# An adaLN transformer block with a rotation: MLP transposes in pairs of batches, the squaring branch and the diagonal sums moved, first MLP products ahead of the last head transposes

## The chip, the core and the metric

The kernel runs on one core of a Trainium2 chip. Five engines work side by side, each through its own queue in order: TensorE (PE; PEld is its weight load), VectorE (DVE), ScalarE (ACT), GpSimd (POOL) and SyncE (SP), which issues most DMAs. They wait for each other by semaphores. The metric is the device time of one execution in microseconds; lower is better. Three timed runs of the kernel before took 293.84, 294.99 and 295.67 us, median 294.99.

## The reference

`x` is 16 batches of 128 tokens with 144 channels, `cond` 16 rows of 144.

```
ada = silu(c) @ W_ada + b_ada                       # six groups of 144 columns
h = layernorm(x) * (1 + scale_msa) + shift_msa
x = x + gate_msa * attention(h)                     # 16 heads of 9, softmax over 128 tokens
h = layernorm(x) * (1 + scale_mlp) + shift_mlp
x = x + gate_mlp * (gelu(h @ W_fc1 + b_fc1) @ W_fc2 + b_fc2)     # 144 -> 576 -> 144

U = qr(P).Q                                         # 144 x 64
R = expm(A)                                         # per batch, A skew 64 x 64 from silu(cond) @ W.T + b
z = x @ U;  z_rot = z @ R
out = x + (z_rot - z) @ U.T
```

All data is float32. `expm` is a polynomial of a scaled matrix followed by squarings: four always, and up to twelve more if a norm asks for them.

## The kernel before, in words

Each engine's program is written out by hand in one order; nothing is scheduled by a tool. A loop over the 16 batches runs attention, with the steps of the elimination that makes U and of the matrix exponential placed between the parts of a batch. The change lies behind that loop, in the closing part (from about 213 us), and in the MLP that follows.

What the closing part does, with the names in the code:

- **The last heads.** `scores_T`, `exponentials`, `values`, `heads_back` (transposes of the head sums), `divided` (on VectorE), `normalized_T` (the last head transposes), `normalized_copied` (on ScalarE), `projection`, `gated` (VectorE), `added` (GpSimd) for batches 14 (`B - 2`) and 15 (`B - 1`).
- **MLP input.** `normalized_again(b)` on VectorE writes the normalized batch; `transposed_again(b)` on TensorE turns its 128 main channels and its 16 remaining channels (copied four times) into two 128 x 128 blocks of PSUM; `modulated_main` on ScalarE evacuates the first into `hT1q`, `modulated_rest` on VectorE the second into `hT2q`. Groups of four batches share a buffer; the code counts them as Q = 0 to 3 (batches 0 to 3 are group 0).
- **fc1 and fc2.** For a group, `fc1_last` makes the fifth part of the hidden units (64 of 576), `fc1_main(Q, k)` four passes over the main channels, `fc1_rest` the remainder pass over the other channels. Between the passes of group Q, the batches of group Q + 1 are transposed. `gelu` runs on ScalarE behind that, the small one (`k == FK`) first; its table is loaded once, ahead of the first. `fc2(b)` follows one group later, and `x2_made` on VectorE adds the result.
- **U and the products.** `U_parts(0)` transposes the elimination's result, `U_parts(1)` multiplies it with P transposed, `scaled_UT` scales it by factors that `scales_of_U` on GpSimd takes from sums of diagonals (`transposed_E` holds those sums on VectorE), `products` multiplies it with the rotations (16 matmuls), and `products_evacuated` writes `M_all`. `U_parts(2)` and `U_copied` bring U into another layout.
- **The squaring branch.** `more_squarings` on TensorE and on VectorE: each loads a flag into a register and branches; with these inputs the body of the branch is jumped over. VectorE then raises `s_R`, for which the products wait.
- **Statistics.** `statistics` and `variances` of batches 13 to 15 on VectorE feed `inverse_roots` on GpSimd, which the normalization of the last group needs.

The order across engines is set by counts: `m_xnT` counts transposed batches, `m_hT` and `m_h2` evacuated ones, `m_xn` two per normalized batch, `s_M` evacuated products.

## Time and profile before

| | |
|---|---|
| timed runs | 293.84, 294.99, 295.67 us (median 294.99) |
| the profiled execution's own time | 293.16 us |
| its span, first to last instruction | 291.40 us |
| TensorE busy | 255.2 us (88%) |
| VectorE, ScalarE, GpSimd busy | 195.3, 130.1, 109.8 us |
| mean granted clock of TensorE | 0.988 of full speed |

Times below are microseconds from the start of the span. Matmuls overlap their successors, so the time from one start to the next tells more than the duration shown. A figure in brackets is the time the engine stood idle before an instruction, with what ended it; "issue" stands where the trace shows no releaser. A float32 matmul of the code appears as two records.

### The profile page before, as it was taken

Reading aid. Unit: us, or ns where it says so; the run is one execution under the profiler, and the core shown is the slowest. Engines: PE = TensorE matmul, PEld = TensorE weight load, DVE = VectorE, ACT = ScalarE, POOL = GpSimd, SP = SyncE. Lnnn points to the kernel's source line nnn. Section 1 sums busy time; section 2 is a strip of 40 time slices with the busy share of each in tenths; the row PEclk is TensorE's granted clock in tenths of the full one; section 3 lists DMA queues with packets and bytes.
Section 4 is the critical chain, followed back from the end, with each engine's and each line's share of the span. In section 5 each row is a group of like instructions: output and inputs, shape, how many; then the busy total and the mean of one; then the engine's idle time right before and its main releaser. Section 6 shows DMA issues by size and latency. Waiting matters only on the chain.

```text
span 291.4 us, 8986 instructions
## 1 busy us (share of the span) xinstructions
PE 255.2 (88%) x3219; PEld 176.2 (60%) x3219; DVE 195.3 (67%) x772; ACT 130.1 (45%) x274; POOL 109.8 (38%) x300
## 2 busy tenths in 40 slices
PE   1798999998998898999979889898875599999994
PEld 1656364566666676667656566766653245675983
DVE  6437875988778868899866856666763755741642
ACT  2115355565564545556625456564352346142121
POOL 7612353454333343565432344241332188600000
PEclk9999999999999989999999999999999979999999
DMA  7947100000000000000000000000000000000014
GB/s 194 254 103 248 82 9 8 11 11 11 2 1 2 3 2 2 1 3 3 2 2 3 2 2 0 4 6 0 4 0 3 0 2 0 2 0 0 3 41 124
DMA packets 9605, 8.41 MB, mean 29 GB/s; under 512 B 1889, under 2 KB 9159, under 8 KB 9433
## 3 DMA queue, kind: packets, MB, share of 16 engines
q1 hardware_dynamic: 9204, 7.07, 8.8%
q10 hardware_dynamic: 356, 0.75, 1.0%
q8 instruction: 27, 0.44, 0.6%
q14 instruction: 18, 0.14, 0.2%
HBM read 6.37 MB, written 1.20 MB: 26 GB/s over the span
## 4 chain that ended last, share of the span: by engine, by line
PE 79%; DVE 9%; issue 7%; ACT 3%; ACTq 1%; DVEq 0%
PE banks L1351 7%; PE banks L1382 6%; PE banks L1394 6%; PE banks L1600 6%; PE banks L1346 5%; PE banks L1212 5%; PE banks L1584 5%; PE banks L1410 5%; PE banks L1455 5%; PE banks L1347 4%; PE banks L1431 2%; PE banks L1420 2%; PE banks L1590 2%; PE banks L1602 1%; PE banks L1432 1%
## 5 line engine op out<-in xcount | busy, mean ns | idle before, releaser
L419 POOL TENSOR_TENSOR shift<-rec,mhalf 64x1 f32<-64x1 f32 x63 | 34.5, 547 | 106.8 <-DVE rec L923 105.9
L983 DVE TENSOR_REDUCE qstk<-banks 128x8 f32<-128x1024 f32 x32 | 39.1, 1222 | 6.6 <-PE banks L1382 6.5
L560 ACT ACTIVATE E<-banks 128x1024 f32<-128x1024 f32 x32 | 32.8, 1025 | 6.3 <-PE banks L1394 5.9
L916 DVE TENSOR_SCALAR turned<-banks 128x1 f32<-128x1 f32 x64 | 9.8, 153 | 28.6 <-PE banks L1455 28.6
L1394 PEld LDWEIGHTS banks<-QM,KT 32*128 32x128 f32 x512 | 17.3, 185 | 14.9 <-issue 14.9
L1382 PE MATMUL banks<-KT,QT 32*128 32x128 f32 x512 | 23.5, 298 | 1.3 <-DVE wskT L742 0.9
L1394 PE MATMUL banks<-QM,KT 32*128 32x128 f32 x512 | 23.3, 295 | 1.5 <-issue 1.5
L1455 PE MATMUL banks<-Z,pick 64*64 64x65 f32 x256 | 21.1, 241 | 2.9 <-DVE Z L928 2.5
L1382 PEld LDWEIGHTS banks<-KT,QT 32*128 32x128 f32 x512 | 17.5, 187 | 7.7 <-issue 7.7
L1410 PE MATMUL banks<-E,V 128*32 128x128 f32 x512 | 20.6, 279 | 1.1 <-ACT E L560 0.6
L1455 PEld LDWEIGHTS banks<-Z,pick 64*64 64x64 f32 x256 | 12.9, 133 | 13.3 <-issue 8.1
L1351 PE MATMUL banks<-ident,qstk 128*128 128x128 f32 x128 | 19.8, 278 | 0.0
L928 DVE SCALAR_TENSOR_TENSOR Z<-banks,coef,Z 128x64 f32<-128x64 f32 x64 | 18.2, 284 | 2.3
L1600 PE MATMUL banks<-wfc2a,gT 128*128 128x144 f32 x128 | 18.6, 288 | 0.0
L1600 PEld LDWEIGHTS banks<-wfc2a,gT 128*128 128x128 f32 x128 | 16.7, 190 | 2.3 <-issue 2.3
L518 ACT ACTIVATE hT<-banks,mod 128x128 f32<-128x128 f32 (+1 forms) x32 | 12.5, 445 | 10.8 <-PE banks L1331 10.8
L1584 PE MATMUL banks<-hT1q,wfc1a 128*128 128x512 f32 x32 | 17.2, 635 | 0.0
L422 POOL TENSOR_TENSOR noted<-coef,mtwo 64x1 f32<-64x1 f32 x63 | 15.1, 239 | 4.9
L1346 PE MATMUL banks<-wqkv,hT 128*128 128x432 f32 x32 | 16.7, 605 | 0.2 <-ACT hT L518 0.2
L525 ACT ACTIVATE hT1q<-banks,mod 128x128 f32<-128x128 f32 x16 | 7.3, 457 | 20.4 <-PE banks L1342 20.4
L552 ACT ACTIVATE qstk<-banks 128x144 f32<-128x144 f32 x16 | 4.9, 308 | 25.3 <-PE banks L1347 25.3
L926 DVE SCALAR_TENSOR_TENSOR coef<-c,rec,noted 128x1 f32<-128x1 f32 x64 | 14.1, 220 | 2.2
(250 smaller groups left out, 553.1 us busy)
## 6 DMA issues: line engine op xcount, KB each, us to landing
gates<-gates_dram SPq DMA_DIRECT2D x1, 2304.0 KB, 8.7
x_all<-in_x_dram SPq DMA_DIRECT2D x4, 288.0 KB, 7.5
out_dram<-x_all SPq DMA_DIRECT2D x8, 144.0 KB, 2.0
wskew<-in_L_cond_W_dram SPq DMA_DIRECT2D x4, 283.5 KB
A<-v SPq DMA_DIRECT2D x63, 4.0 KB
wada<-in_L_cond_W_ada_dram ACTq DMA_DIRECT2D x1, 432.0 KB
wfc1a<-in_L_cond_W_fc_dram SPq DMA_DIRECT2D x1, 288.0 KB
wfc2a<-in_L_cond_W_fc_dram SPq DMA_DIRECT2D x1, 288.0 KB
```

Source lines behind the costliest of these rows:

```text
L419: nc.gpsimd.tensor_tensor(shift[upper64, :], rec[lower, :], mhalf[lower, 0:1], ALU.pow).then_inc(s_root, 1)
L560: nc.scalar.activation(E[:, g, :, :, :].rearrange("p r j t -> p r (j t)"), scored(g), ACT.Exp).then_inc(s_E, 1)
L928: STT(Z[:, cols], bank[7][:, cols], coef[:, :], Z[:, cols], ALU.mult, ALU.add).then_inc(s_step, 1)
L983: nc.vector.tensor_reduce(qstk[b % 2][:, 8 * g:8 * g + 8, D:D + 1].rearrange("p (j r) a -> p r (j a)", r=4), scored(g).rearrange("p r (j m ...
L1346: mm(bank[4][:, 0:3 * C], hT1[:, :], wqkv1[:, :], start=True, stop=False)
L1351: ins = pe.transpose(dst[:, 128 * j:128 * j + 128], stack[:, 4 * j:4 * j + 4, :].rearrange("p h s -> p (h s)"), ident[:, :])
L1382: ins = mm(bank[r][:, 128 * j:128 * j + 128], QT[rows, 2 * g + j, :], KT[b % 3][rows, 2 * g + j, :], start=True, stop=True)
L1394: ins = mm(bank[r][:, 128 * j:128 * j + 128], KT[b % 3][rows, 2 * g + j, :], QM[rows, 2 * g + j, :], start=True, stop=True)
L1410: ins = mm(bank[6][own, cols], weights[:, first:first + 32], E[:, g, 2 * (i % 2) + p, i // 2, :], start=(p == 0), stop=(p == 1))
L1455: ins = mm(bank[7][own, cols], pick[own, at:at + 1].to_broadcast([RD, RD]), Z[own, cols], start=True, stop=True)
L1584: mm(bank[k][:, :], wfc1a[:, 128 * k:128 * k + 128], hT1q[Q % 2][:, :], start=True, stop=False)
L1600: mm(dst, gT[Q % 2][:, k, cols], wfc2a[:, k, :], start=(k == 0), stop=False)
```

## The change

It does four things, all in the closing part and in the MLP:

1. `transposed_again(n)` transposes two batches at a time (batches 2n and 2n + 1), which lie side by side in PSUM; `m_xnT` counts pairs. The evacuations stay one per batch, each waiting for its pair.
2. `more_squarings` stands on TensorE behind the projection of batch 14, ahead of `U_parts(1)`, and on VectorE behind the copy of the elimination's result. TensorE no longer waits for the scaled U before the branch, but before the second pair of transposes.
3. The diagonal sums are a function of their own, `diagonals`, at the start of VectorE's closing part.
4. `fc1_last(0)` stands directly behind the last `heads_back`; `normalized_T(B - 1)` follows it, `projection(B - 1)` follows the first main pass, and `U_parts(2)` the third. The batches of group 1 are transposed behind the second and the fourth main pass of group 0, those of later groups behind the first and the third. On VectorE the normalizations of batches 4 to 7 spread over the closing part, and `U_copied`, the statistics and the variances stand behind evacuations of group 1.

The program's order on TensorE, from the transposes of batch 15's head sums (`Osb`) on. `ON` are the last head transposes, `xnq` and `xrq` the MLP transposes, `wproj` the projection, `wfc1a` and `wfc1b` fc1. Before:

```order
L1420 MATMUL banks<-ident,Osb 128x128 [waits s_pr,s_O]
L1420 MATMUL banks<-ident,Osb 128x128
L1341 MATMUL banks<-ident,xnq 128x128 [waits m_h2,m_hT,m_xn]
L1342 MATMUL banks<-ident,xrq 128x128
L1426 MATMUL banks<-ident,ON 128x128 [waits s_on,m_hT]
L1427 MATMUL banks<-ident,ON 16x128
L1341 MATMUL banks<-ident,xnq 128x128 [waits m_hT,m_h2,m_xn,s_oT]
L1342 MATMUL banks<-ident,xrq 128x128
L1431 MATMUL banks<-wproj,oT 128x144 [waits s_oT]
L1432 MATMUL banks<-wproj,oT 128x144
L1575 MATMUL banks<-hT1q,wfc1a 64x256 [waits m_h2,m_hT,s_ldm]
```

Now:

```order
L1432 MATMUL banks<-ident,Osb 128x128 [waits s_pr,s_O]
L1432 MATMUL banks<-ident,Osb 128x128
L1585 MATMUL banks<-hT1q,wfc1a 64x256 [waits m_h2,m_hT,s_ldm]
L1585 MATMUL banks<-hT1q,wfc1a 64x256
L1588 MATMUL banks<-hT2q,wfc1b 64x256 x2
L1438 MATMUL banks<-ident,ON 128x128 [waits s_on]
L1439 MATMUL banks<-ident,ON 16x128
L1594 MATMUL banks<-hT1q,wfc1a 128x512 [waits s_M]
L1443 MATMUL banks<-wproj,oT 128x144 [waits s_oT]
L1444 MATMUL banks<-wproj,oT 128x144
L1594 MATMUL banks<-hT1q,wfc1a 128x512 [waits s_M]
L1352 MATMUL banks<-ident,xnq 128x128 [waits m_h2,s_pr,m_hT,m_xn]
```

The transposes of batches 2 and 3 have left this place (they stand ahead of the products), and head transposes and projection stand behind fc1's first passes.

VectorE, from the gated addition of batch 15 (`tmp`) to the evacuations of group 1 (`hT2q`). `xnq` and `xrq` are normalizations, `U` and `U2m` the copies of U, `stats` and `mv` statistics and variances. Before:

```order
L934 TENSOR_TENSOR tmp<-banks,gates 128x144 [waits s_x1,s_proj]
L899 TENSOR_SCALAR xnq<-x_all,mv,rstd 128x128 [waits s_rstd2,m_xnT]
L901 TENSOR_SCALAR xrq<-x_all,mv,rstd 128x4x16
L976 COPY U<-banks 128x64 [waits s_Up]
L978 TENSOR_SCALAR U2m<-banks,group 128x64 x4
L899 TENSOR_SCALAR xnq<-x_all,mv,rstd 128x128 [waits s_rstd2,m_xnT]
L901 TENSOR_SCALAR xrq<-x_all,mv,rstd 128x4x16
```

and, behind two more normalizations:

```order
L938 BN_STATS stats<-x_all 128x6 [waits s_x1] x3
L953 BN_AGGR mv<-stats 128x2 [waits s_st1]
L953 BN_AGGR mv<-stats 128x2 x3
L908 TENSOR_SCALAR hT2q<-banks,mod2r 128x128 [waits m_xnT] x4
```

Now:

```order
L936 TENSOR_TENSOR tmp<-banks,gates 128x144 [waits s_x1,s_proj]
L901 TENSOR_SCALAR xnq<-x_all,mv,rstd 128x128 [waits s_rstd2,m_xnT]
L903 TENSOR_SCALAR xrq<-x_all,mv,rstd 128x4x16
L910 TENSOR_SCALAR hT2q<-banks,mod2r 128x128 [waits m_xnT] x2
L981 COPY U<-banks 128x64 [waits s_Up]
L983 TENSOR_SCALAR U2m<-banks,group 128x64 x4
L910 TENSOR_SCALAR hT2q<-banks,mod2r 128x128 [waits m_xnT] x2
L940 BN_STATS stats<-x_all 128x6 [waits s_x1] x3
L955 BN_AGGR mv<-stats 128x2 [waits s_st1]
L955 BN_AGGR mv<-stats 128x2 x3
```

Three of the four normalizations have moved ahead of or next to the gated addition, and statistics and variances stand behind the evacuations of group 1 instead of ahead of them.

The diff, with changes of pure counting (a wait for `b // 2 + 1` pairs in place of `b + 1` batches) left out:

```diff
         def main_in(b):
-            return bank[5][:, 256:384] if b < 4 else bank[7][:, 0:128]
+            at = 128 * (b % 2)
+            return bank[5][:, 256 + at:384 + at] if b < 4 else bank[7][:, at:at + 128]
...
             modulated_main(0)
             exponentials(B - 1, 0)
+            modulated_main(1)
             normalized_copied(B - 2)
             exponentials(B - 1, 1)
-            modulated_main(1)
             heads_copied(B - 1)
             modulated_main(2)
+            modulated_main(3)
             normalized_copied(B - 1)
-            modulated_main(3)
...
             dve.wait_ge(s_mod2r, 2)
+            diagonals()
             modulated_rest(0)
+            modulated_rest(1)
             divided(B - 2)
             transposed_E()
-            modulated_rest(1)
+            more_squarings()
+            normalized_again(4)
             gated(B - 2)
             scaled_UT()
-            more_squarings()
+            normalized_again(5)
+            modulated_rest(2)
+            modulated_rest(3)
             products_evacuated(0)
             divided(B - 1)
-            modulated_rest(2)
             products_evacuated(1)
-            modulated_rest(3)
             products_evacuated(2)
             products_evacuated(3)
+            normalized_again(6)
             gated(B - 1)
-            normalized_again(4)
-            U_copied()
-            for j in range(1, 4):
-                normalized_again(4 + j)
-            for b in range(B - 3, B):
-                statistics(b)
-            variances(B - 4, B)
+            normalized_again(7)
...
                 if Q + 1 < NQ:
                     for j in range(4):
                         modulated_rest(4 * Q + 4 + j)
+                        if Q == 0 and j == 1:
+                            U_copied()
+                if Q == 0:
+                    for b in range(B - 3, B):
+                        statistics(b)
+                    variances(B - 4, B)
...
-            def transposed_again(b):
-                pe.wait_ge(m_xn, 2 * b + 2)
-                wait(pe, m_hT, b)
-                wait(pe, m_h2, b)
-                if b >= 4:
+            def transposed_again(n):
+
+                pe.wait_ge(m_xn, 4 * n + 4)
+                wait(pe, m_hT, 2 * n)
+                wait(pe, m_h2, 2 * n)
+                if n >= 2:
                     pe.wait_ge(s_pr, B)
...
+                for b in (2 * n, 2 * n + 1):
+                    pe.transpose(main_in(b), xnq[:, b % 4, :], ident[:, :])
+                    ins = pe.transpose(rest_in(b), xrq[:, b % 4, :, :].rearrange("p a n -> p (a n)"), ident[:, :])
+                ins.then_inc(m_xnT, 1)
...
                 pe.wait_ge(s_Y, 1 + SQ)
-                pe.wait_ge(s_UT, 2)
-                pe.wait_ge(m_h2, 2)
-                pe.wait_ge(m_hT, 2)
+                pe.wait_ge(s_ET, 2)
                 pe.wait_ge(s_oT, 2 * B - 2)
...
-            pe.wait_ge(m_hT, 1)
+            pe.wait_ge(m_hT, 2)
             normalized_T(B - 2)
             scores_T(B - 1, 1)
-            pe.wait_ge(s_oT, 2 * B - 2)
-            pe.wait_ge(s_ET, 2)
-            transposed_again(1)
             projection(B - 2)
+            more_squarings()
             U_parts(1)
             values(B - 1, 1)
-            more_squarings()
+            pe.wait_ge(s_UT, 2)
+            transposed_again(1)
             products()
             heads_back(B - 1)
-            transposed_again(2)
-            pe.wait_ge(m_hT, 3)
-            normalized_T(B - 1)
-            pe.wait_ge(s_oT, 2 * B)
-            transposed_again(3)
-            projection(B - 1)
             pe.wait_ge(s_ldm, 16 * (7 + 2 * FK))
             for Q in range(NQ):
                 fc1_last(Q)
+                if Q == 0:
+                    normalized_T(B - 1)
                 for k in range(FK):
                     if Q == 0:
                         pe.wait_ge(s_M, k + 1)
                     fc1_main(Q, k)
                     if Q == 0 and k == 0:
+                        projection(B - 1)
+                    if Q == 0 and k == 2:
                         U_parts(2)
-                    if Q + 1 < NQ:
-                        transposed_again(4 * Q + 4 + k)
+                    if Q + 1 < NQ and k % 2 == (1 if Q == 0 else 0):
+                        transposed_again(2 * Q + 2 + k // 2)
```

## Rows read from the trace of the kernel before

**Rows 1.** The page, section 1: busy time and share of an engine.

```profile
PE 255.2 (88%) x3219; PEld 176.2 (60%) x3219; DVE 195.3 (67%) x772; ACT 130.1 (45%) x274; POOL 109.8 (38%) x300
```

**Rows 2.** Windows: length, busy us per engine, granted clock, DMA share, GB/s.

```profile
220.00:225.00 5.00, 2.14 (x38) 1.54 (x38) 1.61 (x5) 0.74 (x2) 0.24 (x1) 1.00 0.02 5
...
230.00:235.00 5.00, 2.00 (x8) 1.15 (x8) 3.28 (x17) 2.10 (x4) 2.06 (x4) 0.95 0.01 3
235.00:240.00 5.00, 5.00 (x21) 1.75 (x21) 3.28 (x10) 2.22 (x5) 4.37 (x9) 0.71 0.00 0
```

**Rows 3.** Timeline of TensorE, 218 to 239: start, duration, instruction, [idle before, releaser].

```profile
218.78 0.48 PE L1486 MATMUL banks<-PT,ET 64*128 64x144 f32 x2
...
221.30 1.21 PE L1565 MATMUL banks<-UT,Xm 64*64 64x144 f32 x32 [1.46 <-DVEq L888]
222.44 0.44 PE L1420 MATMUL banks<-ident,Osb 128*128 128x128 f32 x2
222.71 0.27 PE L1341 MATMUL banks<-ident,xnq 128*128 128x128 f32 x1
...
224.66 0.30 PE L1426 MATMUL banks<-ident,ON 128*128 128x128 f32 x1 [1.56 <-issue]
...
226.62 0.65 PE L1575 MATMUL banks<-hT1q,wfc1a 128*64 128x256 f32 x4
...
233.24 0.30 PE L1341 MATMUL banks<-ident,xnq 128*128 128x128 f32 x1 [3.00 <-DVE hT2q L908]
...
238.48 0.65 PE L1575 MATMUL banks<-hT1q,wfc1a 128*64 128x256 f32 x4
```

**Rows 4.** Timeline of the other engines, 213 to 239.

```profile
213.98 0.32 POOL L441 TENSOR_TENSOR dB<-Z,eye 64x64 f32<-64x64 f32 x1
...
215.08 1.01 ACT L560 ACTIVATE E<-banks 128x1024 f32<-128x1024 f32 x1
...
215.89 0.20 DVE L964 TENSOR_REDUCE usc<-dG 64x1 f32<-64x64 f32 x1
...
216.62 0.22 DVE L965 TENSOR_REDUCE usc<-dB 64x1 f32<-64x64 f32 x1
...
219.59 0.33 DVE L971 TENSOR_SCALAR UTr<-banks,usc 64x128 f32<-64x128 f32 x1
...
223.13 0.46 ACT L525 ACTIVATE hT1q<-banks,mod 128x128 f32<-128x128 f32 x1 [2.84 <-PE banks L1342]
...
229.90 1.28 ACT L628 ACT_TABLE_LOAD   x1
...
231.19 0.38 ACT L628 ACTIVATE gTl<-banks 128x256 f32<-128x256 f32 x1
...
231.40 0.72 DVE L938 BATCH_NORM_STATS2 stats<-x_all 128x6 f32<-128x144 f32 x3
...
237.39 0.34 DVE L899 TENSOR_SCALAR xnq<-x_all,mv,rstd 128x128 f32<-128x128 f32 x1
...
238.04 0.33 DVE L899 TENSOR_SCALAR xnq<-x_all,mv,rstd 128x128 f32<-128x128 f32 x1
```

**Rows 5.** The chain that ended last, 218 to 245: start, length, what.

```profile
218.19 0.25 PE banks L1431 x2
...
234.89 1.71 PE banks L1584 x2
...
240.62 0.11 PE banks L1341
...
240.84 0.86 PE banks L1584 x2
...
244.17 1.07 PE banks L1590 x8
```

**Rows 6.** Windows of half a microsecond, columns as in rows 2.

```profile
101.00:101.50 0.50, 0.18 (x4) 0.21 (x4) 0.43 (x2) 0.50 (x1) 0.42 (x2) 0.89 0.00 0
...
234.50:235.00 0.50, 0.50 (x4) 0.50 (x3) 0.07 (x1) 0.07 (x1) 0.42 (x2) 0.51 0.00 0
```

More of the change, by code:

```diff
@@ L233, in main_in @@
         def main_in(b):
-            return bank[5][:, 256:384] if b < 4 else bank[7][:, 0:128]
+            at = 128 * (b % 2)
+            return bank[5][:, 256 + at:384 + at] if b < 4 else bank[7][:, at:at + 128]
         def rest_in(b):
-            return bank[4][:, 256:384] if b < 4 else bank[6][:, 0:128]
+            at = 128 * (b % 2)
+            return bank[4][:, 256 + at:384 + at] if b < 4 else bank[6][:, at:at + 128]
         s_rep, s_repP, s_mod2r = (sem(n) for n in ("s_rep", "s_repP", "s_mod2r"))
@@ L521, in modulated_main @@
             def modulated_main(b):
-                act.wait_ge(m_xnT, b + 1)
+                act.wait_ge(m_xnT, b // 2 + 1)
                 wait(act, m_fc1, b // 4 - 1)
@@ L895, in normalized_again @@
             def normalized_again(b):
-                wait(dve, m_xnT, b - 3)
+                wait(dve, m_xnT, b // 2 - 1)
                 dve.wait_ge(s_rstd2, b // 4 + 1)
@@ L904, in modulated_rest @@
             def modulated_rest(b):
-                dve.wait_ge(m_xnT, b + 1)
+                dve.wait_ge(m_xnT, b // 2 + 1)
                 wait(dve, m_fc1, b // 4 - 1)
@@ L954, in variances, with diagonals @@
                 ins.then_inc(s_var2, 1)
-            def transposed_E():
-                dve.wait_ge(s_ETp, 1)
-                for p in range(2):
-                    nc.vector.tensor_copy(ET[:, p, :], bank[4][0:RD, 512 - RD:512]).then_inc(s_ET, 1)
+            def diagonals():
                 dve.wait_ge(s_diag, 2)
@@ L965, in transposed_E @@
                     nc.vector.tensor_reduce(usc[own, 1:2], dB[RD:2 * RD, :], AX.X, ALU.add).then_inc(s_dred, 1)
+            def transposed_E():
+                dve.wait_ge(s_ETp, 1)
+                for p in range(2):
+                    nc.vector.tensor_copy(ET[:, p, :], bank[4][0:RD, 512 - RD:512]).then_inc(s_ET, 1)
             def scaled_UT():
@@ L1331, in inputs_T @@
                 pe.transpose(bank[4][0:C2, 128:256], xn[:, C1:C], ident[:, :]).then_inc(s_xnT, 1)
-            def transposed_again(b):
-                pe.wait_ge(m_xn, 2 * b + 2)
-                wait(pe, m_hT, b)
-                wait(pe, m_h2, b)
-                if b >= 4:
-                    pe.wait_ge(s_pr, B)
-                if b >= 12:
-                    pe.wait_ge(m_tmp, b // 4 * 4 - 8)
-                pe.transpose(main_in(b), xnq[:, b % 4, :], ident[:, :])
-                pe.transpose(rest_in(b), xrq[:, b % 4, :, :].rearrange("p a n -> p (a n)"), ident[:, :]).then_inc(m_xnT, 1)
+            def transposed_again(n):
[3 more added lines that the diff above has]
+                if n >= 2:
+                    pe.wait_ge(s_pr, B)
+                if n >= 6:
+                    pe.wait_ge(m_tmp, 4 * (n // 2) - 8)
+                for b in (2 * n, 2 * n + 1):
+                    pe.transpose(main_in(b), xnq[:, b % 4, :], ident[:, :])
+                    ins = pe.transpose(rest_in(b), xrq[:, b % 4, :, :].rearrange("p a n -> p (a n)"), ident[:, :])
+                ins.then_inc(m_xnT, 1)
             def qkv(b):
@@ L1476, in more_squarings @@
                         ins.then_inc(s_xsp, 1)
+                    wait(pe, s_xs, XSQ + 1)
             def U_parts(part):
@@ L1480, in U_parts @@
                     pe.wait_ge(s_step, RD)
-                    pe.wait_ge(m_h2, 1)
+                    pe.wait_ge(m_h2, 2)
                     pe.transpose(bank[4][0:RD, 512 - RD:512], Z[0:RD, RD:2 * RD], ident[0:RD, 0:RD]).then_inc(s_ETp, 1)
@@ L1484, in U_parts @@
                     pe.wait_ge(s_ET, 2)
-                    pe.wait_ge(m_h2, 2)
                     mm(bank[4][:, 0:C], twice(ET[:, :, :]), PT[:, :], start=True, stop=True).then_inc(s_UTp, 1)
```

## The prediction

> **What bounds the kernel now.** The page comes first: TensorE is busy 88% of the span [rows 1], so the question is where it is not, or where it is slow. The windows of five microseconds show it: 2.14 us of work between 220 and 225, 2.00 between 230 and 235, and from 235 to 240 a full engine at a mean clock of 0.71 [rows 2]. The timeline of TensorE puts names to this [rows 3]. The products of the rotation start at 221.30, after 1.46 us of standing at the squaring branch. The last head transpose starts at 224.66, after 1.56 us. The second MLP transposes of group 1 start at 233.24, after 3.00 us, released by VectorE. In the half microsecond from 234.5 the granted clock is 0.51 [rows 6], the lower of TensorE's two levels (1.2 of 2.4 GHz), after an engine that had stood still for 3 us; the mean of 0.71 behind it makes 2.9 us more at that level, 3.4 in all. The chain gives the price [rows 5]: a pair of fc1 passes that takes 0.86 us takes 1.71 there. From 238.48 on TensorE works without such a hole until the last stores, so what the change moves must be earned before fc1's remainder pass for group 1 (244.17), and what is earned there moves the end: 291.40 - 244.17 = 47.2 us follow it unchanged.
>
> **The change, part by part.** I cut the stretch at four borders on TensorE: products (221.30), first fc1 matmul of group 0 (226.62), first fc1 matmul of group 1 (238.48), remainder of group 1 (244.17) [rows 3, 5].
>
> *Up to the products.* The diagonal sums go ahead of the first evacuations: GpSimd has the diagonals at 213.98 + 0.32 = 214.30, and the four sums run from 215.89 to 216.84, 0.95 us [rows 4]; so they will end at 215.3. Two evacuations of 0.4 follow, 216.1, then the transposition of the elimination's result. The exponentials of the last batch (215.08 to 216.09 before) start behind a pair of transposes instead of one, 0.3 later, and the values behind them too. The wait for two modulated batches ahead of the head transposes asks ScalarE for one more operation of 0.46 after the exponentials, beside the values: hidden. Projection (two halves of 0.25 [rows 5]) ends near 218.6. Then the squaring branch, which cost TensorE 1.46 us [rows 3]. It now starts at 218.1 to 218.6 (whether it waits for the queued matmuls to finish, no row shows), so U starts at 219.5 to 220.0 instead of 218.78; its scaled copy, ready 1.14 us behind it before (219.92), comes as long behind it now [rows 3, 4]; the second pair of transposes takes 0.5, and the products start at 221.15 to 221.7. So the branch still stands in TensorE's way: it is moved in front of U, not hidden. VectorE's own branch, from about 216.9, hides behind TensorE's scores and projection; behind it on VectorE wait a normalization, the gated addition and U's copy, none of which could start before 218.6. Border 1: -0.15 to +0.4; I take **+0.15**.
>
> *Products to fc1.* Before 226.62 - 221.30 = 5.32. Now only the products (to 222.44) and two transposes of the heads (to 222.71) lie between: 1.41, as batches 2 and 3 are transposed ahead of the products, and the last head transposes and projection behind the first fc1 passes. The evacuations of batches 2 and 3 need 0.2 + 2 x 0.46 = 1.1 us from the products' start, less than 1.41: hidden by the products. **-3.9**.
>
> *fc1 of group 0.* Before 238.48 - 226.62 = 11.86. The work in it at full clock: fourth part 1.0, four main passes 4 x 0.86 + 0.2 = 3.6, remainder 1.07, U 0.27, four batches of transposes 4 x 0.24, and newly the head transposes 0.23 and the projection 0.5: 7.65 [rows 5]. The rest is waiting. The 3.00 us hole was VectorE's queue: three normalizations, statistics, variances, and only then the evacuation that TensorE wanted; now those stand ahead of fc1 or behind the evacuations. What is late next is ScalarE: after the pair of batches 4 and 5 it evacuates batch 4, loads the gelu table, does the small gelu and only then evacuates batch 5. Before, load and gelu took from 229.90 to 231.57, 1.67 us; with two evacuations of 0.46 and 0.2 to start, 2.8 [rows 4]. TensorE has two main passes and U between the pairs, 2 x 0.91 + 0.27 = 2.1: a new wait of 0.7. The next fc1 needs batches 6 and 7, 1.1 us behind their pair, against 1.07 of remainder: 0.05. Total 8.4: **-3.45**.
>
> Here a rule speaks against the change. The row shows the table load at 1.28 us and its gelu starting at once behind it [rows 4]. The Trainium skill (ScalarE: Activation LUTs, What ACT_TABLE_LOAD costs) charges a switch of tables with a drain of 1.38 us beside a load of 1.28. By that rule the new wait would be 2.1 us and the whole gain 1.4 smaller; the trace does not agree, since neither side of the load shows a gap, and it gets no chance of its own.
>
> *fc1 of group 1.* Before 244.17 - 238.48 = 5.69. The same work takes 1.08 + 3.6 + 4 x 0.24 = 5.65. Statistics (0.72) and variances (0.4) now stand between the last evacuation and the normalization of batches 8 and 9, 0.65 each (237.39 to 238.04) [rows 4]: 2.4 us from about the start of fc1, against 2.1 of TensorE's work ahead of the pair. A wait of 0.3: **+0.2**. GpSimd's additions wait for nothing later than before, SP's stores hang on the last stage alone, and in groups 2 and 3 two main passes (1.8 us) follow a pair while ScalarE needs 0.46 + 0.38 + 0.46 + 0.2 = 1.5: nothing.
>
> *An unpriced stand.* At 224.66 TensorE starts although ScalarE's evacuation, the last thing it waits for, ended at 223.13 + 0.46 = 223.6, and the trace names nobody for the microsecond between [rows 3, 4]. It lies 3.4 us behind the branch. The change may drop it (0) or carry it to another instruction behind the branch, longer (2). The nearest row is this one, so I keep it whole: **+1.06**.
>
> Sum: 0.15 - 3.9 - 3.45 + 0.2 + 1.06 = **-5.9 us**. The profiled execution took 293.16 us (span 291.40 and 1.76 around it); 293.16 - 5.9 = 287.2. That execution lies 1.83 below the median of the three timed runs (294.99) and 0.68 below their lowest, so I put the changed kernel's median half of 1.83 higher: **288.1 us**.
>
> **The rivals.** *The stand goes.* Before, TensorE got on at 224.66, 3.4 us after the branch let it go. If the delay runs from the branch, as for something fetched then, it ends now at 222.8 to 223.3, where fc1 starts anyway, and most of the 1.06 is gained too: 287.0. The Trainium skill (Advanced Engine Details and Errata, ISA Cache) lets instructions come in lines of 256, which would fit; no row here proves it.
>
> *The clock falls again.* Against: the 3 us stand that came before the fall at 234.5 goes, and the thin 220 to 225 passed without a fall of the clock. For: in the half microsecond from 101.0 it went to 0.89, on the way to the lower level, while TensorE was busy 0.18 of 0.50 [rows 6], and 213 to 222 stays thin. One stay of 3.4 us at the lower level costs 1.6: gain 4.3, 289.7.
>
> *Pairs make longer waits.* Evacuating two batches takes 0.9 us behind each pair where one took 0.45, and VectorE must do the same work in 17.6 us (213.6 to 231.2) instead of 25. If four pairs each wait 0.8 us more than I count, the gain is 2.7: 291.3, the edge of no change.
>
> *Slower.* The lower clock, once granted, lasts. Between products and remainder TensorE has 1.4 + 7.65 + 5.65 = 14.7 us of work, and each microsecond of it costs about one more at the lower level (0.86 against 1.71). The gain is gone at 6 us of such work, 12 us of lower level; at all 14.7 the kernel takes 288.1 + 14.7 = 302.8. Against it: the stay at 234.5 lasted 3.4 us, and a busy engine got the clock back.
>
> That the change does not do what it says is excluded: both engines' order shows it.
>
> **The numbers.** Forecast 0.52; the stand goes 0.14; clock falls again 0.16; longer waits 0.14, half of it within 1%; slower 0.04. About 1%, 2.95 us, is what a measurement of this kernel can tell from no change, so faster means below 292.0: 0.52 + 0.14 + 0.16 + 0.07 = 0.89, of which I move 0.02 to the rest for the unnamed: 0.87, same 0.09, slower 0.04. The range reaches from the profiled time less 7.4 (no stand, the earlier branch, 0.3 of the new waits), 285.8, to just past the longer waits, 291.6.
>
> **What would show it.** Right: fc1 of group 0 starts 3 to 4 us earlier, near 223; between its passes TensorE waits once, about 0.7 us, for ScalarE behind the table load; fc1 of group 1 starts near 231; the granted clock is 1.00 from 213 to the end. Wrong: a stand of over 1.5 us behind the branch, a fall of the clock before 240, or over 1 us of waiting for VectorE at the pair of batches 8 and 9.

## The result

| | before | after |
|---|---|---|
| timed runs, first measurement | 293.84 to 295.76 us, median 295.33 (4) | 285.68 to 288.00 us, median 287.47 (4) |
| ratio of the two | | 0.9743, 95% interval 0.9702 to 0.9784 |
| second measurement, with the experiments | 291.36 to 297.69 us, median 293.05 (17) | 285.36 to 286.41 us, median 285.54 (4) |
| ratio of the two | | 0.9739, 95% interval 0.9675 to 0.9803 |
| profiled execution, its span | 293.16, 291.4 us | 287.11, 285.3 us |

(Each ratio is taken from the runs in the fast state alone, so it is not the quotient of the medians.) The changed kernel is 2.6% faster; the forecast was 288.1 us.

The page of the changed kernel, section 1, against [rows 1]; TensorE has the same work and a span 6.1 us shorter:

```profile
PE 254.8 (89%) x3219; PEld 177.4 (62%) x3219; DVE 194.8 (68%) x772; ACT 129.2 (45%) x274; POOL 108.8 (38%) x300
```

The windows of five microseconds, columns as in [rows 2], against the 2.14 us of work between 220 and 225 and the 2.00 between 230 and 235 there:

```profile
220.00:225.00 5.00, 4.52 (x68) 3.12 (x68) 3.08 (x12) 2.20 (x4) 0.54 (x2) 1.00 0.02 5
225.00:230.00 5.00, 5.00 (x24) 2.58 (x20) 3.77 (x14) 2.00 (x4) 0.49 (x1) 1.00 0.01 3
230.00:235.00 5.00, 4.54 (x28) 2.04 (x27) 3.81 (x19) 3.77 (x9) 1.31 (x2) 1.00 0.00 0
```

TensorE is never idle for long any more, and its granted clock is 1.00 in all three, as it is in the windows from 213 to 220 and from 235 to 245. The timeline of TensorE puts places to it. Its lines answer to [rows 3], but the loop ahead of this stretch came out 1.86 us longer in this execution (213.59 before, 215.45 here, at the first scores of the closing part), so lengths are to be compared, not starts:

```profile
215.45 0.73 PE L1406 MATMUL banks<-QM,KT 32*128 32x128 f32 x16
...
218.11 0.21 PE L1493 MATMUL banks<-ident,Z 64*64 64x64 f32 x1 [1.12 <-DVE hT2q L910]
...
220.95 0.51 PE L1496 MATMUL banks<-PT,ET 64*128 64x144 f32 x2 [0.34 <-issue]
...
222.76 1.21 PE L1575 MATMUL banks<-UT,Xm 64*64 64x144 f32 x32
...
224.27 0.65 PE L1585 MATMUL banks<-hT1q,wfc1a 128*64 128x256 f32 x4
...
225.28 0.33 PE L1438 MATMUL banks<-ident,ON 128*128 128x128 f32 x1
...
231.00 0.30 PE L1352 MATMUL banks<-ident,xnq 128*128 128x128 f32 x1 [0.46 <-issue]
...
232.63 0.65 PE L1585 MATMUL banks<-hT1q,wfc1a 128*64 128x256 f32 x4
...
238.16 1.14 PE L1600 MATMUL banks<-hT2q,wfc1r 17*128 17x512 f32 x8
```

What is to be seen: the products follow the first scores after 7.31 us (7.71 before), fc1 of group 0 follows the products after 1.51 (5.32), with nothing between them but the products themselves and one pair of head transposes; the last head transposes stand behind fc1's first part. Three waits of over 0.3 us are left: 1.12 for VectorE in front of the elimination's transposed result, 0.34 behind the branch, 0.46 in front of batches 6 and 7. The last is ScalarE's, as its timeline shows. The table load ends at 230.16 and the gelu starts at 230.17; behind both stands the evacuation of batch 5, from 230.45 to 230.90, for which the transposes at 231.00 had to wait:

```profile
228.41 0.46 ACT L527 ACTIVATE hT1q<-banks,mod 128x128 f32<-128x128 f32 x1 [2.22 <-PE banks L1353]
228.88 1.28 ACT L630 ACT_TABLE_LOAD   x1
230.17 0.38 ACT L630 ACTIVATE gTl<-banks 128x256 f32<-128x256 f32 x1
230.45 0.45 ACT L527 ACTIVATE hT1q<-banks,mod 128x128 f32<-128x128 f32 x1
231.67 0.81 ACT L527 ACTIVATE hT1q<-banks,mod 128x128 f32<-128x128 f32 x2 [0.77 <-PE banks L1353]
```

**One measure for all kernels.** From the first scores of the closing part to the remainder pass of group 1, on TensorE, in four stages: up to the products, to fc1 of group 0, to fc1 of group 1, to its remainder. Each length is the difference of two starts in the timeline (the last border of the kernel before is 244.10 there, not the 244.17 at which the chain of [rows 5] takes it up). What follows the last border takes 47.1 to 47.4 us in both kernels.

| profiled kernel | to products | to fc1, group 0 | to fc1, group 1 | to its remainder | sum |
|---|---|---|---|---|---|
| before | 7.71 | 5.32 | 11.86 | 5.62 | 30.51 |
| before, second profile | 7.71 | 5.04 | 10.27 | 5.62 | 28.64 |
| after | 7.31 | 1.51 | 8.36 | 5.53 | 22.71 |
| after, second profile | 7.32 | 1.51 | 8.36 | 5.52 | 22.71 |

So the change is worth 5.9 to 7.8 us in this stretch, by which execution of the old kernel it is held against. The new one repeats itself to a hundredth here; the old one does not, and the experiments show why that is part of the answer.

### The profile page after: what moved, and what is told of

Its sections match the earlier page's. It is cut to its first block, busy times and chain, and to the rows that moved or that the text cites. A ratio compares the mean times of both kernels' runs of the same rounds, so it can differ in the third digit from the quotient of the medians.

```text
span 285.3 us, 8968 instructions
## 1 busy us (share of the span) xinstructions
PE 254.8 (89%) x3219; PEld 177.4 (62%) x3219; DVE 194.8 (68%) x772; ACT 129.2 (45%) x274; POOL 108.8 (38%) x300
## 4 chain that ended last, share of the span: by engine, by line
PE 81%; DVE 8%; issue 6%; ACT 2%; ACTq 1%; POOL 0%; DVEq 0%; POOLq 0%
PE banks L1363 7%; PE banks L1394 7%; PE banks L1406 6%; PE banks L1610 6%; PE banks L1358 5%; PE banks L1221 5%; PE banks L1594 5%; PE banks L1467 5%; PE banks L1422 5%; PE banks L1359 4%; PE banks L1443 2%; PE banks L1432 2%; PE banks L1600 2%; PE banks L1444 1%; PE banks L1612 1%
## 5 line engine op out<-in xcount | busy, mean ns | idle before, releaser
L1394 PE MATMUL banks<-KT,QT 32*128 32x128 f32 x512 | 24.2, 304 | 1.3 <-DVE wskT L744 0.9
L1394 PEld LDWEIGHTS banks<-KT,QT 32*128 32x128 f32 x512 | 18.1, 193 | 7.9 <-issue 7.9
L1594 PE MATMUL banks<-hT1q,wfc1a 128*128 128x512 f32 x32 | 16.0, 606 | 0.0
L1363 PEld LDWEIGHTS banks<-ident,qstk 128*128 128x128 f32 x128 | 15.8, 146 | 0.2
```

What stands on the lines that cost most here:

```text
L1363: ins = pe.transpose(dst[:, 128 * j:128 * j + 128], stack[:, 4 * j:4 * j + 4, :].rearrange("p h s -> p (h s)"), ident[:, :])
L1394: ins = mm(bank[r][:, 128 * j:128 * j + 128], QT[rows, 2 * g + j, :], KT[b % 3][rows, 2 * g + j, :], start=True, stop=True)
L1594: mm(bank[k][:, :], wfc1a[:, 128 * k:128 * k + 128], hT1q[Q % 2][:, :], start=True, stop=False)
```

## The experiments

**The branch alone, in its new place.** In the kernel before:

```diff
             projection(B - 2)                  # TensorE
+            more_squarings()
             U_parts(1)
             values(B - 1, 1)
-            more_squarings()
+            pe.wait_ge(s_UT, 2)
             products()
...
             modulated_rest(1)                  # VectorE
+            more_squarings()
             gated(B - 2)
             scaled_UT()
-            more_squarings()
```

> The kernel before with one part of the change: the squaring branch moved, on TensorE ahead of U, on VectorE ahead of the gated addition. It has to wait for ScalarE's second evacuation (ends at 219.26 before), so U starts near 220.8 instead of 218.78, its scaled copy is ready 1.14 later, and the products start some 0.65 us later than before (their distance from the first scores of the closing part 8.36 instead of 7.71). Theory A, the unnamed stand of 1.06 us in front of the last head transpose comes from the branch and runs from it: it is gone here, products to fc1 takes 4.26 instead of 5.32, and the kernel is 0.4 us faster in all. Theory B, the stand belongs to its place (a thin stretch behind two short transposes): it stays, 5.32, and the kernel is 0.65 us slower.

Measured: 294.70 us (ratio 1.01, 1.0048 to 1.0152), stages 8.73, 5.12, 11.89, 5.62, sum 31.36. TensorE's timeline:

```profile
220.21 0.81 PE L1487 MATMUL banks<-PT,ET 64*128 64x144 f32 x2 [1.89 <-issue]
...
221.96 1.98 PE L1566 MATMUL banks<-UT,Xm 64*64 64x144 f32 x32
...
225.13 0.30 PE L1426 MATMUL banks<-ident,ON 128*128 128x128 f32 x1 [0.60 <-ACT hT1q L525]
```

The stand in front of the last head transposes is gone: TensorE waits 0.60 there, and goes on 0.10 behind the end of ScalarE's evacuation (225.03). But TensorE stood 1.89 us ahead of U. In this place the branch still waits for ScalarE's evacuation of batch 1, which ended at 218.90, while the last queued matmul had ended at 218.32; the load of the flag came at 219.1, with nothing queued, and all of load and branch was paid for. The changed kernel has no such wait in its branch. The windows behind the stand show the lower clock level, at which the products take 1.98 us instead of 1.21:

```profile
220.00:221.00 1.00, 0.79 (x6) 0.55 (x10) 0.00 (x0) 0.00 (x0) 0.00 (x0) 0.59 0.10 25
221.00:222.00 1.00, 1.00 (x21) 0.59 (x20) 0.62 (x2) 0.00 (x0) 0.00 (x0) 0.50 0.00 0
```

Of the 1.06 us that the stand's end gave to the second stage, the slower products took 0.77 back. Theory A had the sum wrong: by itself this part of the change gains nothing. The stand is gone, as theory A said, but that the branch was its cause does not follow, as the second executions below show.

**The branch back in its old place**, in the changed kernel:

```diff
             projection(B - 2)                  # TensorE
-            more_squarings()
             U_parts(1)
             values(B - 1, 1)
             pe.wait_ge(s_UT, 2)
+            more_squarings()
             transposed_E()                     # VectorE
-            more_squarings()
...
             scaled_UT()
+            more_squarings()
```

> The changed kernel with the squaring branch back in its old place, behind U and the last values, ahead of the second pair of transposes. U then starts some 0.4 us earlier than in the changed kernel, its copy is waited for, then the branch takes 1.46 and the pair 0.5: products about 0.75 us later (8.06 from the first scores instead of 7.31). Theory A, a stand comes 3.4 us behind the branch: with the branch's end 0.7 us ahead of the products it falls on the first fc1 matmuls, and products to fc1 or the fc1 stage of group 0 takes 1 to 1.4 us more as well; in all +1.8 to +2.1. Theory B, the stand belonged to the old place of the last head transpose: only +0.75.

Measured: 287.14 us (0.9767, 0.9702 to 0.9832); stages 7.80, 1.51, 8.37, 5.52, sum 23.20: +0.49, and no stand behind the branch. So moving the branch is worth half a microsecond of the 5.9 to 7.8, and in this execution no delay runs from the branch.

**No branch at all**, in either kernel:

```diff
-                asked = pe.value_load(flag[0:1, 0:1])          # and the same on VectorE
-                with pe.If(asked > 0):
...
```

> The kernel before without the squaring branch on either engine (it leaves out the extra squarings that a larger generator would ask for; these inputs ask for none). The products start when U's copy is ready, some 1.35 us earlier. Theory A (the unnamed stand comes from the branch): products to fc1 also falls from 5.32 to 4.26, in all -2.4 us. Theory B (it belongs to its place): 5.32 stays, in all -1.35.

> The changed kernel without the squaring branch on either engine (extra squarings left out, which these inputs do not ask for). If the move has hidden the branch but for what the trace shows in front of U, U starts 0.35 to 0.5 us earlier and the products with it: -0.4 us. If the branch still costs TensorE its whole length in its new place, -1.2 to -1.5 us.

Measured, without it in the kernel before: 290.76 us (0.9896, 0.9832 to 0.9960), stages 6.65, 4.33, 11.73, 5.63, sum 28.34. Without it in the changed kernel: 284.68 us (0.9719, 0.9644 to 0.9794), stages 6.90, 1.52, 8.36, 5.52, sum 22.30. The branch cost 1.06 us ahead of the products and costs 0.41 now. Without it TensorE still stands 0.40 us in front of the products, for the copy of U:

```profile
220.51 1.21 PE L1536 MATMUL banks<-UT,Xm 64*64 64x144 f32 x32 [0.40 <-issue]
```

The stand in front of the last head transposes is gone here too (4.33 instead of 5.32), again in a single profile. The records of TensorE's own sequencer show why the branch costs less in its new place, first of the kernel before (line, instruction, length in ns, start), then of the changed one:

```profile
L1467 PEldq TENSOR_LOAD <-flag x1: 485/485/485, 220.2 to 220.2; - x1
```

```profile
L1468 PEldq COMPARE_BRANCH  x1: 353/353/353, 220.8 to 220.8; - x1
```

```profile
L1477 PEldq TENSOR_LOAD <-flag x1: 488/488/488, 220.0 to 220.0; - x1
```

```profile
L1478 PEldq COMPARE_BRANCH  x1: 352/352/352, 220.5 to 220.5; - x1
```

Before, flag load and branch ran from 220.2 to 221.15 with nothing queued: the products at 221.30 stood behind all of it. Now the load runs at 220.0, while the two halves of the projection (from 219.85 and 220.20, 0.4 to 0.5 each) are still being executed. TensorE's sequencer ran ahead of the matmuls that it had queued, so the branch behind queued work was paid for only where it outlasted that work: 0.34 us of standing (220.61 to 220.95).

**The last head transposes first again**, in the changed kernel:

```diff
             heads_back(B - 1)
+            pe.wait_ge(m_hT, 4)
+            normalized_T(B - 1)
+            projection(B - 1)
...
                 fc1_last(Q)
-                if Q == 0:
-                    normalized_T(B - 1)
...
-                    if Q == 0 and k == 0:
-                        projection(B - 1)
```

> The changed kernel with the last head transposes and the last projection ahead of the first fc1 pass again, as before. Products to fc1 grows from 1.51 by two transposes (0.25), the wait for ScalarE's two copies (0.28 and 0.25, some 0.7 with the start) and the projection (0.5), about 1.35; fc1 of group 0 loses the 0.73 us of work that stood in it. Theory: what the move earned is the wait alone, +0.6 us in all. Rival: the moved work covered waits in fc1 of group 0, which come up again: +1.3.

Measured: 289.09 us (0.9884, 0.9780 to 0.9987); stages 7.31, 4.00, 7.70, 5.52, sum 24.53: +1.82, more than either theory. TensorE's waits there:

```profile
223.90 0.44 PE L1432 MATMUL banks<-ident,Osb 128*128 128x128 f32 x2
225.15 0.30 PE L1438 MATMUL banks<-ident,ON 128*128 128x128 f32 x1 [0.81 <-DVE ON L948]
...
226.07 0.51 PE L1443 MATMUL banks<-wproj,oT 128*128 128x144 f32 x2 [0.51 <-ACT oT L574]
...
226.76 0.44 PE L1585 MATMUL banks<-hT1q,wfc1a 128*64 128x256 f32 x2
```

I had counted ScalarE's copies and not the 0.81 us for VectorE, whose division of the heads stands behind an evacuation of the products. The order of heads and fc1 is worth 1.8 us: 2.49 in the stage up to fc1, of which fc1 of group 0, relieved of the moved work, gives 0.66 back.

**VectorE's old order** for the copies of U, the statistics and the variances, in the changed kernel:

```diff
             normalized_again(7)
+            U_copied()
+            for b in range(B - 3, B):
+                statistics(b)
+            variances(B - 4, B)
...
-                        if Q == 0 and j == 1:
-                            U_copied()
-                if Q == 0:
-                    for b in range(B - 3, B):
-                        statistics(b)
-                    variances(B - 4, B)
```

> The changed kernel with VectorE's old order in fc1 of group 0: the copies of U, the statistics and the variances of the last batches ahead of the evacuations for group 1. VectorE waits for U (229.5), then works 1.5 + 0.72 + 0.4 us before it evacuates batches 4 and 5, so the pair of batches 6 and 7 comes near 232.7 instead of 231.00. Theory: a hole of about 2 us on TensorE, fc1 of group 0 +1.7 us, and the granted clock stays at 1.00 since the hole is shorter than the 3 us before: in all +1.5 to +1.8. Rival: the clock falls behind this hole too, which adds 1.6: +3.3.

Measured: 290.33 us, 286.59 to 292.57 (0.9856, 0.9791 to 0.9921); stages 7.30, 1.76, 11.20, 7.29, sum 27.55. TensorE's timeline and the windows behind it:

```profile
233.11 0.45 PE L1350 MATMUL banks<-ident,xnq 128*128 128x128 f32 x1 [1.89 <-DVE hT2q L910]
```

```profile
233.00:234.00 1.00, 0.89 (x4) 0.72 (x4) 0.00 (x0) 0.00 (x0) 0.92 (x2) 0.51 0.00 0
...
239.00:240.00 1.00, 1.00 (x3) 0.34 (x2) 0.00 (x0) 0.00 (x0) 0.84 (x3) 0.58 0.00 0
```

The hole is 1.89 us, 1.43 more than the 0.46 of the changed kernel. Most of the other 3.4 us of the 4.84 is a clock at its lower level from 233 to past 239. So a hole shorter than the 3 us of before can be followed by a fall, as the rival had it, though not with its price of 1.6. The profiled execution is one of the longest of the ten (292.40 us; the shortest took 286.59, and no profile shows whether its clock fell there), so only the 1.43 is taken from here. With the branch (0.49) and the order of heads and fc1 (1.82) that makes 3.74 of the 5.9 to 7.8 us; transposing in pairs and spreading the normalizations were not tried alone, so the rest is not shared out among them.

**ScalarE's gelu one place later**, in the changed kernel:

```diff
-                    if j == 0:
+                    if j == (1 if Q == 0 else 0):
                         gelu(Q, FK)
```

> The changed kernel with one step of ScalarE moved: in group 0 the small gelu, with the table load of 1.28 us, comes behind the evacuations of batches 4 and 5 instead of between them. Theory: the wait of 0.46 us on TensorE in front of the pair of batches 6 and 7 goes, and nothing else comes up, as the load is over when that pair's evacuations are wanted: -0.46 us. Rival: the load now holds up the evacuation of batches 6 and 7, and fc1 of group 1 starts no earlier: 0.

Measured: 286.62 us (0.9768, 0.9659 to 0.9878); stages 7.31, 1.51, 7.72, 5.52, sum 22.06: -0.65, the 0.46 and 0.2 more. The wait is gone:

```profile
229.44 1.13 PE L1594 MATMUL banks<-hT1q,wfc1a 128*128 128x512 f32 x2
230.41 0.27 PE L1352 MATMUL banks<-ident,xnq 128*128 128x128 f32 x1
```

From the start of the main pass to that of the transposes it is 0.97 us, against 1.58 in the changed kernel (229.42 to 231.00): 0.61 by starts, where the bracket shows 0.46. The theory holds: what was left of the wait was the table load with its small gelu.

**The hole filled**, in the kernel before, with needless matmuls (first 7, then 3):

```diff
+                    if Q == 0 and k == 1:
+                        pe.wait_ge(s_M, 4)
+                        for n in range(7):
+                            mm(bank[3][:, :], wfc1a[:, 0:128], hT1q[0][:, :], start=True, stop=True)
                     if Q + 1 < NQ:
                         transposed_again(4 * Q + 4 + k)
```

> The kernel before with seven needless matmuls of 512 columns (0.43 us each, 3.0 in all, into a bank that is written again afterwards) put into the hole of 3.00 us in front of the second transposes of group 1. Theory: it is the standing still that lets the granted clock fall at 234.5; with TensorE at work it stays at 1.00, and the work behind it is done 1.6 us sooner: fc1 of group 0 as long as before (11.9), fc1 of group 1 5.69 less 0 at the stage that stood at full clock, the pair of fc1 passes at 234.5 takes 0.86 instead of 1.71; in all -1.6 us. Rival: the fall has another cause (it also comes in the loop, where no such hole is): 0, or up to +0.3 if the needless work runs over.

> The kernel before with three needless matmuls of 512 columns in the hole in front of the second transposes of group 1; each runs as two passes of 0.43 us, 2.6 us in all, so 0.4 us of the hole stays (seven of them took 6.17 us and ran over). Theory: the clock stays at 1.00 and the stage from fc1 of group 0 to fc1 of group 1 falls from 11.86 to 10.2, the stage behind it stays at 5.6 to 5.7: work added, 1.6 us gained. Rival: 0.4 us of standing, or the thin stretch ahead of it, lets the clock fall all the same: 11.9.

Measured, with seven: 295.42 us (1.0055, 0.9993 to 1.0117), stages 7.59, 4.34, 13.08, 5.62, sum 30.63; each matmul is two passes, so they took 6.17 us and ran over. With three: 292.44 us (0.9969, 0.9926 to 1.0012), stages 7.71, 5.77, 11.06, 5.62, sum 30.16. Neither is told from the kernel before by its time. In both the clock stays at 1.00 behind the filled hole, and from the second transposes of group 1 to its fc1 it is 3.60 and 3.63 us instead of 5.24: that difference, 1.6 us, is the price of one fall here. That it was the filling that kept the clock up does not follow: below, the unfilled hole stays without a fall too. And in the second kernel, the clock fell at another place, behind the standing in front of the last head transposes. Its timeline and windows:

```profile
223.20 0.30 PE L1426 MATMUL banks<-ident,ON 128*128 128x128 f32 x1 [1.56 <-issue]
...
230.03 2.74 PE L1678 MATMUL banks<-hT1q,wfc1a 128*128 128x512 f32 x6
233.04 0.30 PE L1341 MATMUL banks<-ident,xnq 128*128 128x128 f32 x1 [0.26 <-DVE hT2q L908]
```

```profile
224.00:225.00 1.00, 0.88 (x5) 0.88 (x5) 0.24 (x1) 0.31 (x2) 0.00 (x0) 0.63 0.00 0
...
227.00:228.00 1.00, 1.00 (x5) 0.36 (x2) 0.00 (x0) 0.00 (x0) 0.00 (x0) 0.66 0.09 16
```

**Both kernels once more.**

> The kernel before, unchanged, executed once more with a profile. The stand of 1.06 us in front of the last head transpose was there in the first profile of it and not in the filled-hole kernel, whose instructions are the same up to that place. Theory A, it belongs to the program (where its instructions lie): it is there again, products to fc1 5.3. Theory B, it comes and goes from execution to execution of the same program: products to fc1 may be 4.3 instead.

> The changed kernel, unchanged, on the same chip as the three others, and with a second profile. If the gain of the closing part is the program's, the four stages come out as before (7.31, 1.51, 8.36, 5.53). The loop ahead of it, which the change leaves alone, had its clock fall twice in the first profile; theory A, that comes with the program: again twice; theory B, it varies between executions: once.

Measured: before 291.28 us (one run), after 285.54. The kernel before, second profile:

```profile
224.29 0.30 PE L1426 MATMUL banks<-ident,ON 128*128 128x128 f32 x1 [1.29 <-ACT hT1q L525]
...
232.87 0.30 PE L1341 MATMUL banks<-ident,xnq 128*128 128x128 f32 x1 [2.99 <-DVE hT2q L908]
```

```profile
223.03 0.46 ACT L525 ACTIVATE hT1q<-banks,mod 128x128 f32<-128x128 f32 x1 [2.84 <-PE banks L1342]
```

```profile
230.00:235.00 5.00, 2.13 (x8) 0.94 (x8) 3.25 (x15) 2.11 (x4) 2.36 (x5) 1.00 0.01 3
235.00:240.00 5.00, 5.00 (x28) 2.31 (x28) 3.44 (x10) 3.25 (x7) 4.37 (x9) 1.00 0.00 0
```

The same program with the same hole of 2.99 us, and the clock did not fall behind it: the stage takes 10.27 instead of 11.86. The stand came back, shorter: ScalarE's evacuation ended at 223.49 and the transposes started at 224.29, 0.80 us later, instead of 1.06 in the first profile and 0.08 in the kernel with seven matmuls, which is the same program up to there. So neither the fall nor the stand is a fixed property of the program. In the changed kernel, whose four stages repeat, the clock fell twice in the loop in the first profile and not at all in the second. That execution took 286.41 us, more than the other three of its measurement, as its start was slower. TensorE's timeline shows the transposes of the weights at 0.42 us up to 25.2 and 0.27 from 26.0 on, where the kernel before had 0.27 from 21.9. The record gives the granted clock as 1.00 there, so this slow stretch shows only in the lengths of the matmuls.

```profile
24.98 0.42 PE L1180 MATMUL banks<-ident,wskew 126*128 126x126 f32 x1
...
26.02 0.27 PE L1180 MATMUL banks<-ident,wskew 126*128 126x126 f32 x1
```

The loop's falls vary between executions, as theory B said, though there were none and not one.

**A tuned version.** The changed kernel with the gelu's place from above, and:

```diff
+            exponentials(B - 1, 0)             # ScalarE
             modulated_main(0)
-            exponentials(B - 1, 0)
             modulated_main(1)
...
-            diagonals()                        # VectorE
             modulated_rest(0)
             modulated_rest(1)
             divided(B - 2)
             transposed_E()
+            diagonals()
             more_squarings()
-            normalized_again(4)
             gated(B - 2)
             scaled_UT()
-            normalized_again(5)
+            normalized_again(4)
             modulated_rest(2)
...
             products_evacuated(1)
+            normalized_again(5)
```

> The changed kernel with three moves more. ScalarE: the small gelu of group 0 behind the evacuations of batches 4 and 5 (worth 0.65 by itself); the exponentials of the last batch ahead of the evacuation of batch 0. VectorE: the diagonal sums behind the transposed result of the elimination instead of ahead of the first evacuations, and the normalizations of batches 4 and 5 behind the evacuations of batches 2 and 3 and the products'. The evacuations of batches 0 and 1 then start near 216.9 instead of 217.23, the exponentials near 216.4 instead of 217.16, the values and head transposes 0.5 us earlier, and with them the products. Theory: 0.5 + 0.65 = 1.15 us less than the changed kernel between the first scores of the closing part and the remainder of group 1 (22.71 to 21.55). Rival: the diagonal sums now hold up VectorE's branch and the scale of U, the products come no earlier: 0.65 alone.

Measured: 284.61 us (284.47 to 287.10, six runs; 0.9722, 0.9669 to 0.9775), 0.93 below the changed kernel on the same chip; stages 6.95, 1.76, 7.71, 5.53, sum 21.95. It is the fastest complete kernel of these, though the two intervals overlap, so that it beats the changed kernel rests on the stages: -0.76, between the 1.15 of the theory and the 0.65 of the rival. The gelu gives its 0.65, the rest 0.36 at the products instead of 0.5, and the pair of head transposes behind them gives back 0.25:

```profile
218.43 0.21 PE L1493 MATMUL banks<-ident,Z 64*64 64x64 f32 x1 [0.77 <-DVE hT2q L910]
...
224.22 0.68 PE L1432 MATMUL banks<-ident,Osb 128*128 128x128 f32 x2
...
230.95 0.27 PE L1352 MATMUL banks<-ident,xnq 128*128 128x128 f32 x1
```

These two transposes take 0.68 us, 0.44 in the changed kernel. They did so in the kernel with VectorE's old order too (stage 1.76), and I have no cause for it.

## Why the prediction came out as it did, point by point

- **The time.** 288.1 was forecast, 287.47 and 285.54 were measured. That the first is so near is in part luck, as two errors cancel. The sum of -5.9 was reckoned for the profiled executions, and these do lie 6.05 apart; but the stretch that the change touches gave -7.80. The loop ahead, which the change leaves alone, took 1.86 us longer in the profiled run of the changed kernel (its clock fell at 102 and at 163, in the kernel before at 101 alone), and took the difference back.
- **Up to the products: +0.15 forecast, -0.40 measured, outside the bounds.** The step that failed is the branch's price in its new place. I wrote that it is "moved in front of U, not hidden" and charged it 1.46 us. That was too much in the old place already, where 1.06 was the branch and 0.40 the copy of U; and in the new one the load ran under the projection, TensorE stood 0.34, and without the branch 0.41 is gained. What the diagonal sums cost was foreseen: the transposed result started 2.66 us behind the first scores instead of 1.76, with a wait of 1.12 for VectorE. The tuned version gets 0.36 of that back.
- **Products to fc1: -3.9 forecast, -3.81 measured**, 2.49 of it by the order of heads and fc1, as the kernel with the heads first shows. Against the second profile of the kernel before it is -3.53.
- **fc1 of group 0: -3.45 forecast, -3.50 measured**, with the wait that I named, behind the table load, at 0.46 by its bracket instead of 0.7. The forecast took the fall at 234.5 as part of the old kernel. Of the 3.5, 1.6 is that fall, which the kernel before has in some executions only; against its second profile the stage gains 1.91. That the size agrees hangs on which execution was profiled first.
- **fc1 of group 1: +0.2 forecast, -0.09 measured.** The wait for VectorE at batches 8 and 9 did not come. I took 0.65 us for a normalization from [rows 4]; VectorE's timeline now has two starts 0.45 apart, and TensorE's matmuls wait nowhere in the stage:

```profile
233.37 0.31 DVE L901 TENSOR_SCALAR xnq<-x_all,mv,rstd 128x128 f32<-128x128 f32 x1
233.60 0.32 DVE L903 TENSOR_SCALAR xrq<-x_all,mv,rstd 128x64 f32<-128x64 f32 x1
233.82 0.34 DVE L901 TENSOR_SCALAR xnq<-x_all,mv,rstd 128x128 f32<-128x128 f32 x1
...
235.03 0.64 DVE L903 TENSOR_SCALAR xrq<-x_all,mv,rstd 128x64 f32<-128x64 f32 x1
```

  The last of these lines takes 0.64 us instead of 0.32. GpSimd's additions of 144 columns start again at 235.14, and before they ran beside the normalizations of [rows 4]; that they are what makes a normalization longer fits both, but no run separates it.
- **The unpriced stand: +1.06 kept, 0 measured, inside its bounds.** In the changed kernel no instruction of TensorE waits there without a releaser, in either profile. The rival "the stand goes" had this right, but its reason, a delay that runs from the branch, is not shown: the branch in its old place brought no stand back, and the kernel before has it at 1.06 or 0.80 us, while the kernel with seven matmuls, the same program up to there, has none. Its cause is open; what the trace adds is below.
- **The rule weighed.** The Trainium skill (ScalarE: Activation LUTs, What ACT_TABLE_LOAD costs) charges a drain of 1.38 us beside the load of 1.28. The changed kernel does not show one: an activation of 0.46 us from 228.41, the load at 228.88, the gelu at 230.17.
- **What would show it.** Reckoned from the first scores, fc1 of group 0 starts 4.2 us earlier (3 to 4 were named) and fc1 of group 1 7.7 us earlier, with one wait of 0.46 behind the table load, the clock at 1.00, and none of the three signs of a miss.
- **The other rivals.** The clock did not fall again between 213 and 245 in either profile of the changed kernel. The pairs made no longer waits than counted. The slower case did not come. Where only part of the change was made (the branch alone), a standing of 1.89 us was followed by the lower level for over 3 us, and the kernel gained nothing.

## What to carry to other kernels

Price a branch by what its sequencer has queued ahead of it: flag load and branch take 0.84 us here, and they cost 0.41 behind a projection of 0.76 us and 1.06 behind nothing. Profile the old kernel twice before a stand or a slow stretch of it is put into the sum as a gain: here 1.9 us of one execution were not there in the next. Try each part of a change alone, since one of them may gain nothing by itself.

## What the hardware showed that was not expected

- **The clock's lower level comes and goes.** In thirteen of the fourteen profiles TensorE fell to the lower level at one to three of these places, mostly for 3 to 4 us: 101 to 106, 162 to 169, 220 to 228, and 231 to 240. No edit touches the first two. Of the holes in front of group 1's second transposes, those of 3.00 (before), 3.00 (branch alone), 2.83 (no branch) and 1.89 us (VectorE's old order) were followed by a fall, the one of 2.99 (before, again) was not. Of the eight profiles with the changed kernel's order, whole or with one part altered, only the one with the 1.89 has a fall between 213 and 240; the longest standing there in the other seven is 1.14 us. What decides it, these runs do not settle.
- **Instructions arrive in packets of 16 KB.** The page counts 27 of them in 0.44 MB:

```profile
q8 instruction: 27, 0.44, 0.6%
```

  In the three profiles with the stand such a packet was recorded 0.5 to 0.8 us behind the products' start (222.05 against 221.30, 221.76 against 221.20, 220.38 against 219.84). In the kernel with seven matmuls, the same program up to there, it came at 220.06, ahead of the products at 221.15, and there was no stand. The line of 256 instructions in 16 KB that the Trainium skill names (Advanced Engine Details and Errata, ISA Cache) fits the packets' size. That a late packet makes the stand is not shown, and two kernels speak against it as the whole cause: the kernel before without the branch had its packet at 221.43, 0.9 us behind the products' start at 220.51, and the changed kernel has one 0.7 to 0.8 us behind its branch, and neither has a stand.
